# Weights' rounding in single operations, and turned weights that wait for their own chunks only

### Which function is being tuned?

```python
def fp4_quant_dequant(x):            # blocks of 16 along the last dimension
    xb = x.reshape(shape[:-1] + (shape[-1] // BLOCK, BLOCK))
    scale = jnp.max(jnp.abs(xb), axis=-1, keepdims=True) / 6.0
    scale = jnp.maximum(scale, jnp.float32(1e-12))
    xn = xb / scale
    idx = jnp.searchsorted(_MID, jnp.abs(xn))
    q = _GRID[idx] * jnp.sign(xn) * scale
    return q.reshape(shape)
def fp4_linear(x, w):
    return jnp.einsum('bsk,nk->bsn', fp4_quant_dequant(x), fp4_quant_dequant(w))
...
# L0_attn: x (16, 512, 256), 16 heads, latent 32, causal softmax
x = _layernorm(x + _L0_attn_ref(x, ...))
# L0_ffn: w_gate, w_up (704, 256), w_down (256, 704)
gate, y = fp4_linear(x, w_gate), fp4_linear(x, w_up)
x = _layernorm(x + fp4_linear(silu(gate) * y, w_down))
x = _layernorm(x + _L1_attn_ref(x, ...))   # recurrence over 512 steps
x = _layernorm(x + _L1_ffn_ref(x, ...))    # channel mix
```

### What was edited?

A chunk is cut into 9 pieces instead of 7: the three operations of the old piece 3 become pieces 3, 4 and 5. The 72 pieces then fill batches 1 to 12. The order of the turns is changed (up-weights by groups of tiles first), a turn waits for the chunks that hold its own columns and not for all eight, and each turn takes the first free g = 0, 2 or 3 after the batch in which its last chunk is done, one turn to a cycle. By this rule the turns stand in g = 0 and g = 2 of batches 4, 7, 10, 12 and 13.

```diff
-    PIECES = 7
+    PIECES = 9
...
-        for c in range(CC):
-            for i in range(0, self.WU, 4):
+        for i in range(0, self.WU, 4):
+            for c in range(CC):
                 tiles = range(i, min(i + 4, self.WU))
                 self.fills.append([(t * DIM + c * P, P) for t in tiles])
...
         self.pieces = dict(zip(places, range(self.chunks * self.PIECES)))
-        last = places[len(self.pieces) - 1][0]
-        free = [(b, g) for b in range(last + 1, BATCH) for g in (0, 2, 3)]
-        self.turns = dict(zip(free, range(len(self.fills))))
+        ends = {}
+        for (b, g, n), piece in self.pieces.items():
+            ends[piece // self.PIECES] = b
+        self.turns, free = {}, [(b, g) for b in range(self.FIRST_BATCH, BATCH) for g in (0, 2, 3)]
+        for n in range(len(self.fills)):
+            place = next(p for p in free if p[0] > ends[self.chunk_of(n)] and p > max(self.turns, default=(0, 0)))
+            self.turns[place] = n
...
+    def chunk_of(self, n):
+        return max(at + width - 1 for at, width in self.fills[n]) // self.CHUNK
...
         elif part == 3:
             dve.wait_ge(done, before + 4)
             v.tensor_scalar(w, w, BELOW_ONE, None, ALU.mult).then_inc(done, 1)
+        elif part == 4:
             dve.wait_ge(done, before + 5)
             v.tensor_scalar(power.bitcast(I32), w.bitcast(I32), EXPONENT_BITS, None, ALU.bitwise_and).then_inc(done, 1)
+        elif part == 5:
             dve.wait_ge(done, before + 6)
             v.tensor_scalar(power, power, 1.0, None, ALU.max).then_inc(done, 1)
-        elif part == 4:
+        elif part == 6:
...
-        elif part == 5:
+        elif part == 7:
...
     def turn(self, pe, n, bank):
-        pe.wait_ge(self.done, 10 * self.chunks)
+        pe.wait_ge(self.done, 10 * (self.chunk_of(n) + 1))
...
         if n < ups:
-            c, i = n // (ups // CC), 4 * (n % (ups // CC))
+            c, i = n % CC, 4 * (n // CC)
```

### Where does the old version spend its time?

How to read it: one execution, slowest core, us unless ns; L and a number is a source line. 1 busy time by engine, 2 the same in 40 slices (tenths; PEclk the granted TensorE clock), 3 DMA queues, 4 the chain that set the end, 5 groups by cost and what they waited for, 6 DMA issues and landing times.

```text
span 2244.1 us, 92167 instructions
## 1 busy us (share of the span) xinstructions
PE 2186.6 (97%) x37362; PEld 1540.2 (69%) x37362; DVE 1718.1 (77%) x4980; ACT 1060.2 (47%) x2707; POOL 1192.8 (53%) x1680
## 2 busy tenths in 40 slices
PE   9999999999999999999999999998999999999997
PEld 5566565656556555556777777777888888887775
DVE  5788888888887777769999999994555555556997
ACT  4655665656666665552222222222444444443444
POOL 4555555655655555536666666674344444442334
PEclk9999999999999999999999999998999999999999
DMA  4111111211121111111210101100011111111232
GB/s 150 58 49 58 67 63 63 67 58 58 67 67 58 68 58 58 50 52 31 68 33 30 33 31 32 42 24 29 28 33 36 34 33 33 37 49 38 87 94 76
DMA packets 101634, 117.83 MB, mean 53 GB/s; under 512 B 10672, under 2 KB 80080, under 8 KB 101456
## 3 DMA queue, kind: packets, MB, share of 16 engines
q1 hardware_dynamic: 101456, 115.44, 15.8%
HBM read 48.29 MB, written 33.55 MB: 36 GB/s over the span
## 4 chain that ended last, share of the span: by engine, by line
PE 92%; DVE 4%; issue 2%; ACT 1%; POOL 0%; DVEq 0%; ACTq 0%; POOLq 0%
PE ps_state L1734 10%; PE ps_down L1373 7%; PE ps_gate L1366 7%; PE ps_up L1366 7%; PE ps_near L812 6%; PE ps_far L592 5%; PE ps_near L584 5%; PE ps_far L584 4%; PE ps_near L592 3%; PE ps_far L627 3%; PE ps_far L611 3%; PE ps_far L604 3%; PE ps_state L1765 3%; PE ps_state L1737 2%; PE ps_r L2152 2%; PE ps_v L2163 2%
## 5 line engine op out<-in xcount | busy, mean ns | idle before, releaser
L1616 ACT ACTIVATE r_state<-ps_state 128x64 f32<-128x64 f32 x1024 | 228.4, 223 | 288.7 <-PE ps_state L1737 283.9
L1734 PE MATMUL ps_state<-r_state,later_pairs_a 64*64 64x32 f32 x8192 | 338.3, 219 | 24.4 <-ACT r_state L1616 11.7
L1734 PEld LDWEIGHTS ps_state<-r_state,later_pairs_a 64*64 64x64 f32 x8192 | 298.2, 135 | 76.1 <-issue 56.3
L1737 PE MATMUL ps_state<-r_state,later_pairs_a 64*64 64x32 f32 x8192 | 334.8, 220 | 1.2 <-issue 1.1
L480 DVE CUSTOM_DVE_ANT_0 ps_near<-ps_near,mask 128x512 f32<-128x512 f32 (+1 forms) x512 | 270.4, 589 | 83.6 <-PE ps_near L584 83.5
L340 POOL TENSOR_SCALAR_AFFINE_SELECT probsT<-probsT 128x512 f32<-128x512 f32 x256 | 160.6, 640 | 266.1 <-ACT probsT L460 168.2
L1737 PEld LDWEIGHTS ps_state<-r_state,later_pairs_a 64*64 64x64 f32 x8192 | 289.7, 135 | 0.4 <-issue 0.4
L480 DVE CUSTOM_DVE_ANT_0 ps_far<-ps_far,mask 128x384 f32<-128x384 f32 (+1 forms) x512 | 198.3, 457 | 33.6 <-PE ps_far L584 32.5
L1256 POOL TENSOR_TENSOR f_fp<-f_rounded,f_scale 128x960 f32<-128x960 f32 (+2 forms) x67 | 117.3, 1751 | 162.7 <-DVE f_rounded L1345 162.7
L1278 ACT ACTIVATE f_silu<-ps_gate 128x704 f32<-128x704 f32 x64 | 48.4, 757 | 285.8 <-PE ps_gate L1366 285.8
L592 PE MATMUL ps_far<-Q,K 32*128 32x256 f32 (+2 forms) x1536 | 181.2, 416 | 1.2 <-ACT probsT L457 0.5
(11 more groups left out here) (218 smaller groups left out, 5411.7 us busy)
## 6 DMA issues: line engine op xcount, KB each, us to landing
q_swap<-q_sin SPq DMA_DIRECT2D x128, 128.0 KB, 2.1
k_swap<-k_sin SPq DMA_DIRECT2D x128, 128.0 KB, 2.1
xT<-in_xT_dram SPq DMA_DIRECT2D x16, 512.0 KB, 3.7
xtok<-in_x_dram SPq DMA_DIRECT2D x16, 512.0 KB, 3.8
x_rows<-x SPq DMA_DIRECT2D x16, 512.0 KB, 2.9
f_x<-x_rows SPq DMA_DIRECT2D x64, 128.0 KB, 2.1
x_rows<-f_x SPq DMA_DIRECT2D x64, 128.0 KB, 1.8
r_x<-x_rows SPq DMA_DIRECT2D x64, 128.0 KB, 2.1
```

The source lines that it names most:

```text
L1616: nc.scalar.activation(state[:, j % 2, banks, :, t, 0, :], sums[j % 2][:, banks, :, now], ACT.Tanh).then_inc(state_ready[t], 1)
L1734: nc.tensor.matmul(sums[j % 2][half(v), stays, c, now], A[half(v), 3 * q, c, :], last[half(v), stays, c, :], start=False, stop=True, skip_ ...
L1737: out = nc.tensor.matmul(sums[j % 2][half(1 - v), changes, c, now], A[half(v), 3 * q + 1 + was, c, :], last[half(v), changes, c, :], start ...
```

### What were the times without the change?

| | before |
|---|---|
| median of 3 runs | 2249.23 us |
| profiled execution, its own time | 2245.83 us |
| its span | 2244.1 us |
| TensorE busy | 2186.6 us (97%) |
| VectorE busy | 1718.1 us (77%) |
| ScalarE busy | 1060.2 us (47%) |
| GpSimd busy | 1192.8 us (53%) |

### What happened to the run time?

The kernel needs nearly the same time, 0.49% less.

The changed kernel takes 2236.96 us (median of 6 runs, 2236.09 to 2239.47) against 2249.24 us before (6 runs, 2247.06 to 2250.75). The ratio is 0.9951, with a 95% interval of 0.9941 to 0.9961: 12.3 us faster.

A forecast was written before the change was run, and what follows sets the result against it. TensorE was taken to set the pace through the attention stage, with limited VectorE slack. The terms -9.3 + 0.4 + 0.5 + 0.5 + 1.0 = -6.9 us led from 2249.2 to 2242.3 us, range 2238 to 2247.

The forecast's parts named there:

- three rounding operations in one place: Attention stage: three operations (1.01 + 1.42 + 0.43 us) enter the chain ahead of the row maxima; one such cycle is 0.80 us longer.
- as the forecast had it from a first place: Attention stage: a cycle of 15.42 us, 0.80 over its like, with the three operations in the chain of waits.
- 9.3 us forecast: Attention stage: the eight cycles with three operations in one place exceed plain ones by 9.3 us, all on the path.
- 1.5 us of half clock behind the stall: Attention stage: the cycle 3.29 us too long includes a half-clock stretch, which should go with TensorE's stall.
- The added terms: Attention stage: costs of 0.4, 0.5, 0.5 and 1.0 us set against the saving of 9.3 us.
- 0.4 us was to stay of the three operations: Attention stage: 0.4 us of the 9.3 us stays where a single operation of up to 1.4 us stands.
- 0.5 us to be added by 24 more single pieces: Attention stage: 24 more single pieces cost about 0.5 us, at the rate of 48 places costing 1.0 us.
- 0.5 us by the turns' new head groups: Attention stage: five turns at 0.58 and five at 0.73 us make 6.5 us against 6.0 now, so +0.5.
- 1.0 us by turns beside pieces: Attention stage: eight turns share cycles or batches with pieces, where VectorE and ScalarE have less slack; 1.0 us added.
- The 1.0 us for single pieces: Attention stage: 48 places with other pieces cost 0.35, 0.28, 0.22 and 0.17 us, taken as a rate for added pieces.
- The turns' 0.73 and 0.61 us: Attention stage: a turn lengthens its cycle by 0.73 us in head group 2 and 0.61 in group 3.
- The strongest way to the other side, 2256 us,: Attention stage: eight cycles with turns and pieces stall about 1.8 us each, plus 1.5 us half clock; slower by over 0.2%: 0.04.

### Why the forecast had the right cause and too small a gain

The forecast was 2242.3 us, with a range from 2238 to 2247; the kernel took 2236.96 us, 1.0 us below the range. It was said that three rounding operations in one place make VectorE late, so that TensorE waits, and that spreading them gives this back. That is the main cause of the measured gain. With the pieces of single operations and the turns kept late, the kernel took 2233.6 us, 0.9943 of the kernel before on the same chip, no less a gain than the full change's 0.9951. With only the turns moved it took 2247.5 us, a ratio of 1.0006. And with the changed kernel's schedule, but the three operations put together again, it took 2245.9 us, a ratio of 0.9998.

- **The stall is a matter of room.** A place is a point in a cycle where VectorE does a piece of the weights' work; head groups 2 and 3 have two of them. The first place in head groups 0, 2 and 3 takes about 2.1 to 2.2 us of VectorE work without cost, and every microsecond over that lengthens the cycle by a microsecond. Three operations occupied 2.99 to 3.96 us there and cost 0.80 to 1.86 us, without half clock; two occupied 2.53 us and cost 0.34 to 0.44 us; a single one of 1.36 us cost nothing. With two together and one alone the kernel took 2236.8 us, against 2246.6 us for the kernel before on the same chip.
- **Three of the eight cycles stalled in another place, which the forecast did not tell apart.** In batches 1, 3 and 8 the three operations stood in the second place. They were not in the chain of waits there, as the forecast had it from a first place, and each ran at its full speed; they occupied only 1.35 to 1.37 us and still cost 0.47 to 0.56 us. This place has 0.8 to 0.9 us of room.
- **The gain by cycles: 9.3 us forecast, 9.3 us found.** The long cycles of the kernel before (15.09 to 17.91 us) lie on their plain lengths after the change, apart from the turns. The largest of them, 17.91 us, held 1.5 us of half clock behind the stall; that stretch went too, as forecast.
- **The added terms were mis-sized; this is the step that failed.** 0.4 us was to stay of the three operations, 0.5 us to be added by 24 more single pieces, 0.5 us by the turns' new head groups and 1.0 us by turns beside pieces, +2.4 us together. The traces show about -0.7: nothing stays of the three, the cost of single pieces fell from 1.0 to 0.4 us, and that of the turns from 6.0 to 5.9 us. The 1.0 us for single pieces was no rate per piece; it belonged to four cycles. The turns' 0.73 and 0.61 us were taken for the price of head groups 2 and 3, but they go with the number of blocks that a turn transposes: in head groups 2 and 3 alike four blocks cost 0.72 to 0.73 us, three 0.61 and two 0.51, and in head group 0 0.58, 0.48 and 0.37 us. The blocks are the same before and after. A cycle with a turn and pieces (batch 4 g = 2, 15.35 us) is as long as one with a turn alone had been (15.35 us in batch 11), so the single pieces beside a turn stayed within VectorE's room.
- **The rest, about 2 us, is open.** The forecast was worked out from one profiled execution of 2245.83 us and set against a median of 2249.24 us, and the two traces account for 10.1 of the 12.3 us. What the three operations cost differs from run to run: the third lasts 0.43 or 1.40 us as GpSimd happens to stand beside it, and half clock followed in one cycle, in one, in two and in none in the four traces with three operations together, at about 1.5 us each. But the time behind these cycles, up to the end, also differs, from 1316.3 to 1320.6 us in the seven traces. The four kernels that had the threes scattered over 6.6 to 9.1 us in 8 to 25 runs each, the three without them over 1.4 to 3.4 us in 4 to 6 runs; with as few runs (six) the kernel before scattered over 3.7 us. How the 2 us are shared between these two isn't shown.
- **The strongest way to the other side, 2256 us,** assumed that turns beside pieces would stall TensorE like the three operations. The eight cycles with both are 0.48 to 0.73 us over the plain ones, which is a turn's own cost. Its sum was short as well: eight times 1.8 us and 1.5 us of half clock are already the 16 us, without the other added terms of 1.4 us.

### What carries over to other kernels?

In this kernel, work slotted into another stage's slack cost nothing up to the room of its place, and its full excess beyond it: look at how long a piece holds the engine and at which place it stands, not at the engine's busy share, which stayed at 77% here. Read the room from cycles that already overflow (time occupied less time lost), for each kind of place, and compare two of them before trusting it. When one trace shows a cost that depends on a coincidence, compare its execution's time with the median before taking the trace's sum for the gain.

### What did the runs show of the hardware?

A VectorE operation over 128x528 elements in f32 with one input took 0.43 us alone and 1.40 us beside GpSimd's tensor operations, and one of those took 1.48 instead of 1.28 us. In the first place of a cycle it is this threefold length that pushed the three operations over the room: at full speed all three occupied 1.37 us, under the 2.1 us of that place. Half clock came behind some of the longest stalls and not behind others: the cycle of batch 7 g = 2 took 17.91 us in the kernel before and 16.39 us with the turns moved alone, while batch 5 g = 0 took 16.47 us in the first and 18.04 us in the second. Of the nine cycles in three traces in which VectorE was held for 3.9 us or more in head groups 0, 2 and 3, four had it; between 90 and 925 us it came nowhere else in any of the seven traces. No trace shows what decides between them, and no run here tries it.
